# Last expert stage, last feed-forward and the opening of the last attention as one program of 24 blocks

## The chip, the cores and the metric

The kernel runs on the 8 cores of one Trainium2 chip. The batch of 32 sequences is cut in eight, and each core computes its 4 sequences alone, with no exchange between cores. A core has five engines that run side by side and meet at semaphores: TensorE (PE, with its weight loads PEld), VectorE (DVE), ScalarE (ACT), GpSimd (POOL) and SyncE (SP, which here only issues transfers). The metric is the time on the device of the slowest core, in microseconds (us).

## What is computed

An input of 32 x 256 tokens of 128 features goes through four levels. Each level is: half a feed-forward, an attention, half a feed-forward, all on normed tokens and added to the running `x`. What matters here is the end of level 2 and the beginning of level 3:

```python
    x = x + _L2_attn_ref(_layernorm(x, axis=-1), L2_attn_W_qkv)
    x = x + 0.5 * _L2_ffn_ref(_layernorm(x, axis=-1), L2_ffn_Wr, L2_ffn_Wg, L2_ffn_Wu, L2_ffn_Wd, L2_ffn_Sg, L2_ffn_Su, L2_ffn_Sd)
    x = x + 0.5 * _L3_ffn_ref(_layernorm(x, axis=-1), L3_ffn_w_gate, L3_ffn_w_up, L3_ffn_w_down)
    x = x + _L3_attn_ref(_layernorm(x, axis=-1), L3_attn_w_qkv, L3_attn_b_qkv, L3_attn_w_out, L3_attn_b_out)
    x = x + 0.5 * _L3_ffn_ref(_layernorm(x, axis=-1), L3_ffn_w_gate, L3_ffn_w_up, L3_ffn_w_down)
```

`_L2_ffn_ref` is a mixture of experts: a softmax over 16 experts, the best two kept as weights, every expert a gated unit `silu(x Wg) * (x Wu)` of 64 hidden features, and one shared expert of 128. `_L3_ffn_ref` is a gated unit with 384 hidden features, that is three blocks of 128:

```python
        gate = jnp.einsum('bsd,hd->bsh', x, wg)
        up = jnp.einsum('bsd,hd->bsh', x, wu)
        h = jax.nn.silu(gate) * up
        return jnp.einsum('bsh,dh->bsd', h, wd)
```

`_L3_attn_ref` makes positive features of queries and keys, rotates them, and divides two products of them, one of the rotated and one of the plain features:

```python
        q = jax.nn.elu(q) + 1
        k = jax.nn.elu(k) + 1
        rot_q = apply_rope(q)
        rot_k = apply_rope(k)
        attn_num = jnp.einsum('bhid,bhjd->bhij', rot_q, rot_k)
        attn_denom = jnp.einsum('bhid,bhjd->bhij', q, k)
        attn_weights = attn_num / attn_denom
        out = jnp.einsum('bhij,bhjd->bhid', attn_weights, v)
```

## The kernel before

A core holds its 1024 tokens as 8 tiles of 128 tokens in `x_all`. The kernel is a row of 12 stages; each is one program for the five engines, written out by hand (`nc.Block()`), with semaphores (`Signal`) between the engines. Every engine runs its own list in order, so an instruction that waits holds all that stand behind it. At the end of a stage all five engines, SyncE among them, meet before the next one begins.

The feed-forward stages take the tokens in two halves of 4 tiles (512 tokens). For each half `norm_stats` takes means and variances on VectorE, `norm_pool` the power on GpSimd, and `norm_apply` writes the normed tokens `xn` on VectorE; TensorE turns them (`turn_tokens` or `turn_next`, into PSUM bank 0), ScalarE copies them to `ffn_xT`.

- Stage 8 (`ffn2`) is the experts: 9 items per half, each two experts at once, the ninth the shared one. An item is `pair` on TensorE (the routing weights spread by `pick`, then gate and up), a tanh and a copy on ScalarE, two passes on VectorE (gate), one multiplication by the weights on GpSimd, and `down` on TensorE, which stands two items later in TensorE's list. While a half's items run, the other half is normed and routed (`Route2`).
- Stage 9 (`ffn3`) is the last level's feed-forward: 3 items per half, alike but with no routing. Its first half is normed and turned inside stage 8's second half, its second half inside stage 9.
- Stage 10 (`att3`) is the last attention, in four turns, one for each sequence `t` (2 tiles). Before the turns it opens: for t = 0 and t = 1, `turn_tokens`, `project` (queries and keys), `linear` and `exponentials` (ScalarE), `features`, `swap` (TensorE) and `turn_swapped`, `times_cosine`, `rotate`. Plain features (kind 0) and rotated ones (kind 1) are each cut into three bf16 parts (`round_first`, `cut_rest`, `round_second`, `cut_last`). SyncE writes the parts to DRAM (`write`) and reads them back as rows of 72 (`read`, 6 transfers for each half of the heads). Then `denominators` (products of kind 0) and `numerators` (kind 1) follow on TensorE. In each turn ScalarE takes logarithm and exponential of a denominator, and VectorE computes `miss` and `w`.
- Stage 11 is the same feed-forward as stage 9 once more.

```python
        stages = [ffn0, att0, ffn0, ffn1, att1, ffn1, ffn2, att2, ffn2, ffn3, att3, ffn3]
```

## Time and profile before

| what | us |
|---|---|
| median of 3 runs | 832.86 (830.14 to 834.37) |
| the profiled execution, its own time | 833.01 |
| its span on the slowest core, core 3 | 831.1 |
| span of the fastest core, core 1 | 819.4 |

All places in time below are those of core 3, in us from the start of its span; 1.9 us of the execution's own time lie outside the span. Busy shares over the whole span: PE 81%, PEld 54%, DVE 59%, ACT 39%, POOL 25%. The mean granted clock of TensorE is 0.873 on this core. A line such as L1007 is a line of the kernel; a helper's line is shared by all stages that call it. Stage 8 begins at 557.95, stage 9 at 626.25, stage 10 at 645.47 and stage 11 at 805.95.

### The profile page before, as it was taken

What the parts mean: (1) busy time and instruction counts of PE and PEld (TensorE: products, weight loads), DVE (VectorE), ACT (ScalarE), POOL (GpSimd) and SP (SyncE); (2) the same over time, 40 slices, a digit from 0 to 9 for tenths busy, and PEclk for the clock granted to TensorE, in tenths of its full rate; (3) what the DMA queues carried; (4) which work ended last, traced back from release to release, by engine and by line L of the source; (5) the groups of instructions that cost most, each with busy time, mean ns of one, the idle gap of its engine ahead of it and who ended that gap; (6) DMA issues with size and microseconds to landing.
All of it is one profiled execution on the core that took longest, in us unless ns stands there. A gap on an engine that the chain in (4) does not pass through costs nothing. (4 is left out here: it accounts for less than half of the span.)

```text
span 831.1 us, 16313 instructions; the slowest of 8 cores (819.4 to 831.1 us)
## 1 busy us (share of the span) xinstructions
PE 672.6 (81%) x6600; PEld 447.3 (54%) x6600; DVE 487.9 (59%) x1113; ACT 322.6 (39%) x677; POOL 206.3 (25%) x179
## 2 busy tenths in 40 slices
PE   3599999756779898989897988759898358787777
PEld 2377767535647676767675545634565124333334
DVE  5376757457534353434254774446657268989955
ACT  1066656500035353434000322313231459588641
POOL 1223014106101010101000423003240245665430
PEclk9999999955899999999577999869999557689779
DMA  3710000000000000000000000000000232223200
GB/s 105 229 59 3 2 2 3 1 8 32 1 2 3 3 3 2 2 2 3 2 1 0 1 1 0 1 0 1 2 0 1 60 111 87 96 90 103 65 1 25
DMA packets 16234, 23.06 MB, mean 28 GB/s; under 512 B 1776, under 2 KB 12400, under 8 KB 16032
## 3 DMA queue, kind: packets, MB, share of 16 engines
q1 hardware_dynamic: 15104, 21.50, 8.6%
q8 instruction: 52, 0.85, 0.4%
q10 hardware_dynamic: 1056, 0.52, 0.2%
q14 instruction: 22, 0.18, 0.1%
HBM read 18.35 MB, written 3.67 MB: 26 GB/s over the span
## 5 line engine op out<-in xcount | busy, mean ns | idle before, releaser
L2059 PE MATMUL bank<-att_q_rows,att_k_rows 72*128 72x256 bf16 x256 | 48.9, 330 | 33.8 <-DVE att_miss L1828 18.0
L962 POOL TENSOR_TENSOR ffn_hid<-ffn_hid,ffn_share 128x512 f32<-128x512 f32 x32 | 40.7, 1270 | 111.3 <-DVE ffn_hid L922 111.2
L976 ACT ACTIVATE ffn_th<-bank 128x512 f32<-128x512 f32 x36 | 21.6, 599 | 103.7 <-PE bank L1026 103.7
L2059 PEld LDWEIGHTS bank<-att_q_rows,att_k_rows 72*128 72x128 bf16 x256 | 24.5, 112 | 65.8 <-DVE att_miss L1828 22.0
L1531 ACT ACTIVATE att_prob<-bank,att_low 128x256 f32<-128x256 f32 x128 | 50.2, 476 | 23.3 <-DVE att_low L1421 20.4
L1879 POOL TENSOR_TENSOR att_w<-att_miss,att_w 128x512 f32<-128x512 f32 x32 | 45.0, 1407 | 57.2 <-ACT att_miss L1984 34.1
L843 PE MATMUL bank<-wt,ffn_own 128*128 128x128 f32 x256 | 47.5, 352 | 14.0 <-DVE ffn_own L765 14.0
L1421 DVE TENSOR_REDUCE att_low<-bank 128x4 f32<-128x1024 f32 x32 | 39.2, 1224 | 27.7 <-PE bank L1608 27.6
L843 PEld LDWEIGHTS bank<-wt,ffn_own 128*128 128x128 f32 x256 | 42.6, 255 | 21.0 <-DVE ffn_own L765 18.4
L920 DVE SCALAR_TENSOR_TENSOR ffn_hid<-ffn_th,bank 128x512 f32<-128x512 f32 x36 | 24.6, 684 | 43.2 <-ACT ffn_th L976 43.1
L2276 POOL TENSOR_TENSOR att_moved<-att_masked,att_low 128x408 f32<-128x408 f32 x16 | 13.9, 868 | 141.5 <-DVE att_low L2227 141.5
L1007 PEld LDWEIGHTS bank<-wd,ffn_hid 128*128 128x128 f32 x288 | 37.7, 194 | 15.5 <-issue 13.9
L2095 PE MATMUL bank<-att_w,att_v 128*32 128x256 f32 x256 | 43.3, 470 | 2.8 <-POOL att_w L1879 1.5
L1835 DVE TENSOR_TENSOR att_w<-bank,att_inv 128x512 f32<-128x512 f32 x64 | 41.0, 684 | 6.3 <-PE bank L2059 6.3
L417 ACT COPY ffn_xT<-bank 128x512 f32<-128x512 f32 x16 | 9.4, 587 | 87.1 <-PE bank L376 63.2
L1828 DVE TENSOR_TENSOR att_miss<-bank,att_inv 128x512 f32<-128x512 f32 x64 | 41.1, 684 | 3.2 <-ACT att_inv L1998 3.2
L1602 PE MATMUL bank<-att_k,att_q_heads 64*64 64x256 f32 x512 | 41.1, 398 | 1.2 <-issue 1.0
L376 PE MATMUL bank<-const,xn 128*128 128x128 f32 x68 | 17.2, 357 | 28.0 <-DVE xn L351 16.2
L2410 PE MATMUL bank<-mix,prob_spread 128*102 128x128 f32 x256 | 33.1, 285 | 7.5 <-DVE prob_spread L2247 7.5
L1007 PE MATMUL bank<-wd,ffn_hid 128*128 128x128 f32 x288 | 38.6, 279 | 0.6 <-DVE ffn_hid L922 0.3
L1025 PE MATMUL bank<-ffn_xT,wg 128*128 128x512 f32 x64 | 37.5, 669 | 0.0
L1994 ACT ACTIVATE att_inv<-bank 128x512 f32<-128x512 f32 x64 | 34.7, 599 | 6.5 <-PE bank L2059 5.9
(320 smaller groups left out, 1490.5 us busy)
## 6 DMA issues: line engine op xcount, KB each, us to landing
att_q_rows<-parts_dram SPq DMA_DIRECT2D x48, 96.0 KB
att_k_rows<-parts_dram SPq DMA_DIRECT2D x48, 96.0 KB
parts_dram<-att_parts SPq DMA_DIRECT2D x8, 384.0 KB, 3.2
wqkv<-in_L_attn_w_qkv_dram SPq DMA_DIRECT2D x1, 1536.0 KB, 11.3
const<-in_const_dram SPq DMA_DIRECT2D x1, 588.0 KB, 5.1
wd<-in_L_ffn_Wd_dram SPq DMA_DIRECT2D x1, 576.0 KB, 8.7
ffn_raw_int<-in_ffn_w_dram SPq DMA_DIRECT2D x1, 576.0 KB, 4.4
x_all<-in_L_attn_x_dram ACTq DMA_DIRECT2D x2, 256.0 KB, 5.1
```

What stands on the lines that cost most here:

```text
L843: last = pe.matmul(acc[:, k * P:(k + 1) * P], own[:, e % OWN, k * P:(k + 1) * P], g["wt"][:, WE1 + e, :], start=(e == 0 and k == 0), stop= ...
L962: pool.tensor_tensor(h, h, share[:, j % 2, :], ALU.mult).then_inc(hid_ready.sem, 1)
L1007: last = pe.matmul(acc[:, k * P:(k + 1) * P], hid[:, j % HID, k * P:(k + 1) * P], g["wd2"][:, j, :], start=(j == 0 and k == 0), stop=(j == ...
L1025: pe.matmul(gb[j % 2][:, :], wg, xT[:, t, :], start=True, stop=True)
L1421: dve.tensor_reduce(low[:, u % 2, :], unit_b[u % 2].rearrange("p half two c -> p (half two) c"), AX.X, ALU.max, negate=True).then_inc(low_ ...
L1531: last = act.activation(prob[:, u % 2, two, half, :], unit_b[u % 2][:, half, two, :], ACT.Exp, bias=low[:, u % 2, 2 * half + two:2 * half ...
L1602: pe.matmul(unit_b[u % 2][cols, half, two, :], q_heads[rows, t % 2, 4 * u + 2 * two + m, :, :].rearrange("p h i -> p (h i)"), k[rows, t % ...
L1828: dve.tensor_tensor(miss[:, n % 4, :], den_b[n % DEN][:, :], inv[:, n % 4, :], ALU.mult).then_inc(missed.sem, 1)
L1835: dve.tensor_tensor(flat(w[:, n % 6]), num_b[e][:, :], inv[:, n % 4, :], ALU.mult).then_inc(roughed.sem, 1)
L1879: pool.tensor_tensor(flat(w[:, n % 6]), miss[:, n % 4, :], flat(w[:, n % 6]), ALU.mult).then_inc(w_pool.sem, 1)
L2059: last = pe.matmul(banks[e][:, j * S:(j + 1) * S], k_rows[:, kind, 2 * p + e, j * P:(j + 1) * P], q_rows[:, kind, 2 * p + e, :], start=Tru ...
L2095: last = pe.matmul(o_b[32 * grp:32 * grp + 32, 0:S], v[:, t % 2, j, at:at + 32], w[:, (2 * n + e) % 6, j, :], start=(m == 0 and j == 0), s ...
```

## The change

Stages 8, 9 and the opening of stage 10 become the first of two programs inside `att3`. `STAGES` leaves out 8 and 9. The new program has 24 items, numbered n = 0 to 23, in the order of `last_items`: the first half's 9 expert items (0 to 8), four expert items of the second half (9 to 12), the 3 feed-forward items of the first half (13 to 15), the second half's other five expert items (16 to 20), and its 3 feed-forward items (21 to 23). `LAST_R0`, `LAST_Q0`, `LAST_R1` and `LAST_Q1` are 8, 15, 20 and 23, the last item of each group. The hidden tiles have 4 buffers in place of 3. Half by half the results are added (`add_half`), normed (`norms[1]` for the first half's feed-forward, `norms[2]` for the attention's tokens of t = 0 and 1, `norms[3]` for the second half's feed-forward) and turned. The opening's steps for t = 0 and t = 1 stand between the items from n = 19 on; some of them moved from VectorE to GpSimd. The first reads of rows (`read` for kind 0 and 1, first half of the heads) are issued by SyncE inside this program; all later ones, and the table load of ScalarE for logarithm and exponential, stand in the second program, which is the four turns as before.

```diff
-STAGES = list(range(12))
+STAGES = [0, 1, 2, 3, 4, 5, 6, 7, 10, 11]
...
+def last_items():
+    routed = lambda half, a, z: [("experts", half, j) for j in range(a, z)]
+    plain = lambda half: [("plain", half, j) for j in range(3)]
+    return routed(0, 0, 9) + routed(1, 0, 4) + plain(0) + routed(1, 4, 9) + plain(1)
...
+                def gate(n):
+                    stage, half, j = items[n]
+                    dve.wait_ge(tanhed.sem, n + 1)
...
+                def add_half(half, last, acc):
+                    dve.wait_ge(hid_used.sem, last + 1)
...
+                for n in range(len(items)):
+                    gate(n)
+                    if n == 0:
+                        norm_stats(dve, g, norms[0], None, 1)
+                    if n == 1:
+                        norm_apply(dve, g, norms[0], None, 1)
...
+                    if n == LAST_R0 + 1:
+                        add_half(0, LAST_R0, o_b)
+                        norm_stats(dve, g, norms[1], None, 0)
+                    if n == LAST_R0 + 2:
+                        norm_apply(dve, g, norms[1], None, 0)
+                    if n == LAST_Q0 + 1:
+                        add_half(0, LAST_Q0, turned)
+                        norm_stats(dve, g, norms[2], None, 0)
+                    if n == LAST_Q0 + 2:
+                        norm_apply(dve, g, norms[2], None, 0)
+                    if n == LAST_R1:
+                        features(dve, 0)
+                        add_half(1, LAST_R1, o_b)
+                        norm_stats(dve, g, norms[3], None, 1)
+                        turn_swapped(dve, 0)
+                        norm_apply(dve, g, norms[3], None, 1)
+                        cut_rest(dve, 0, 0)
+                        cut_last(dve, 0, 0)
+                    if n == LAST_R1 + 2:
+                        dve.wait_ge(s["cleared"].sem, 2)
+                        values_in(dve, 0)
...
+                add_half(1, LAST_Q1, o_b)
+                turn_swapped(dve, 1)
...
+                times_cosine(pool, 0)
+                norm_pool(pool, g, norms[3], None)
+                rotate(pool, 0)
+                cut_rest(pool, 0, 1)
+                pool.wait_ge(split.sem, split.at(0, 1))
+                cut_last(pool, 0, 1)
+                features(pool, 1)
+                times_cosine(pool, 1)
+                cut_rest(pool, 1, 0)
+                rotate(pool, 1)
+            @block.sync
+            def _(sp):
+                write(sp, 0, 0)
+                read(sp, 0, 0, 0)
+                write(sp, 0, 1)
+                read(sp, 0, 1, 0)
+            @block.scalar
+            def _(act):
+                for n in range(len(items)):
+                    act.wait_ge(pair_ps.sem, n + 1)
+                    if n >= 2:
+                        act.wait_ge(gated.sem, n - 1)
...
+                    if has_share[n]:
+                        at = shares[n]
+                        if at >= 2:
+                            act.wait_ge(hid_ready.sem, at - 1)
+                        act.copy(share[:, at % 2, :], share_b[at % 2][:, :]).then_inc(share_ready.sem, 1)
...
+                    if n == LAST_R0 + 3:
+                        plain_in(act, 0)
+                    if n == LAST_Q0 + 3:
+                        act.wait_ge(s["xT_ps"].sem, 2)
+                        act.copy(xT[:, 0:2, :].rearrange("p t i -> p (t i)"), turned[:, :]).then_inc(s["xT_ready"].sem, 2)
+                    if n == LAST_R1 - 1:
+                        linear(act, 0)
+                        exponentials(act, 0)
+                    if n == LAST_R1:
+                        round_first(act, 0, 0)
+                        plain_in(act, 1)
+                        round_second(act, 0, 0)
+                    if n == LAST_R1 + 1:
+                        linear(act, 1)
+                        exponentials(act, 1)
+                    if n == LAST_R1 + 2:
+                        round_first(act, 0, 1)
+                round_second(act, 0, 1)
+                round_first(act, 1, 0)
...
+                for n in range(len(items)):
+                    if n == LAST_R0 + 4:
+                        turn_next(pe, g, norms[1], turned, plain_ps)
+                    if n == LAST_Q0 + 4:
+                        turn_next(pe, g, norms[2], turned, s["xT_ps"], 2)
+                    if n == LAST_R1 + 1:
+                        down(n - 2)
+                        swap(pe, 0)
+                        down(n - 1)
+                        pe.wait_ge(s["swapped"].sem, 1)
+                        turn_next(pe, g, norms[3], turned, plain_ps)
+                    pair(n)
+                    if n >= 2 and n - 2 not in (LAST_R1 - 1, LAST_R1):
+                        down(n - 2)
...
+                    if n == LAST_R1 - 1:
+                        project(pe, 0)
+                    if n == LAST_R1 + 1:
+                        project(pe, 1)
+                    if n == LAST_R1 + 2:
+                        project_values(pe, 0)
+                down(len(items) - 2)
+                down(len(items) - 1)
+                pe.wait_ge(gated.sem, len(items))
+                denominators(pe, 0, 0)
+                denominators(pe, 0, 1)
+                pe.wait_ge(s["v_ready"].sem, 1)
+                swap(pe, 1)
...
-                x_in(0)
-                linear(0)
-                exponentials(0)
-                for kind in range(2):
-                    round_first(0, kind)
-                    round_second(0, kind)
...
-                for t in range(2):
-                    if t >= 1:
-                        pe.wait_ge(s["swapped"].sem, s["swapped"].at(t - 1, 1))
-                    turn_tokens(pe, g, ln, turned, s["xT_ps"], t)
-                    project(t)
-                    swap(t)
-                denominators(0, 0)
-                denominators(0, 1)
-                pe.wait_ge(s["cleared"].sem, 2)
-                project_values(0)
```

TensorE, the end of the feed-forward and the opening of the attention before (`ffn_9` is stage 9, `att_10` stage 10; L1127 and L1128 are gate and up, L1137 the down products, L376 turns tokens, L2042 is `project`, L2047 `swap`, L2059 the row products, L2053 `project_values`):

```order
L1137 MATMUL bank<-wt,ffn_9_hid 128x128 x12
L1077 UNCONDITIONAL_BRANCH
L2037 UNCONDITIONAL_BRANCH
L376 MATMUL bank<-const,xn 128x128 x2
L2042 MATMUL bank<-att_10_xT,wqkv 128x256 x2
L2047 MATMUL bank<-att_10_feat,const 128x512
L376 MATMUL bank<-const,xn 128x128 x2
L2042 MATMUL bank<-att_10_xT,wqkv 128x256 x2
L2047 MATMUL bank<-att_10_feat,const 128x512
L2059 MATMUL bank<-att_10_q_rows,att_10_k_rows 128x256 x8
L2053 MATMUL bank<-wqkv,att_10_xT 128x128 x2
```

The same work now, from item 20 on (L2107 and L2108 are gate and up, L2084 `down`, L415 turns the tokens of `norms[3]`, L1884 `project`, L1889 `swap`, L1898 `project_values`, L1904 the row products):

```order
L2084 MATMUL bank<-wd,att_10_hid 128x128 x8
L1889 MATMUL bank<-att_10_feat,const 128x512
L2084 MATMUL bank<-wd,att_10_hid 128x128 x4
L415 MATMUL bank<-const,xn 128x128 x4
L2107 MATMUL bank<-ffn_xT,wt 128x512
L2108 MATMUL bank<-ffn_xT,wt 128x512
L1884 MATMUL bank<-att_10_xT,wqkv 128x256 x2
L2107 MATMUL bank<-ffn_xT,wt 128x512
L2108 MATMUL bank<-ffn_xT,wt 128x512
L1898 MATMUL bank<-wqkv,att_10_xT 128x128 x2
```

`project` for t = 1 and `project_values` moved between the second half's feed-forward items, and `swap` for t = 0 stands between the last two expert `down` products; behind these rows come item 23's pair, three `down` products, the first row products and `swap` for t = 1.

TensorE before in stage 8's second half, from item 11's pair on (`ffn_8`; L1022 is the product with `pick`, L1025 and L1026 gate and up, L1007 `down`, L404 turns the first half's normed tokens; the last row is item 13's):

```order
L1022 MATMUL bank<-wT,pick 128x512
L1025 MATMUL bank<-ffn_xT,wg 128x512
L1026 MATMUL bank<-ffn_xT,wu 128x512
L1007 MATMUL bank<-wd,ffn_8_hid 128x128 x4
L1022 MATMUL bank<-wT,pick 128x512
L1025 MATMUL bank<-ffn_xT,wg 128x512
L1026 MATMUL bank<-ffn_xT,wu 128x512
L1007 MATMUL bank<-wd,ffn_8_hid 128x128 x4
L404 MATMUL bank<-const,xn 128x128 x4
L1022 MATMUL bank<-wT,pick 128x512
```

The same stretch now, from item 10's pair on (L2102 is the product with `pick`; the last row is item 12's):

```order
L2102 MATMUL bank<-wT,pick 128x512
L2107 MATMUL bank<-ffn_xT,wg 128x512
L2108 MATMUL bank<-ffn_xT,wu 128x512
L2084 MATMUL bank<-wd,att_10_hid 128x128 x4
L2102 MATMUL bank<-wT,pick 128x512
L2107 MATMUL bank<-ffn_xT,wg 128x512
L2108 MATMUL bank<-ffn_xT,wu 128x512
L2084 MATMUL bank<-wd,att_10_hid 128x128 x4
L415 MATMUL bank<-const,xn 128x128 x4
L2102 MATMUL bank<-wT,pick 128x512
```

Before, the first half's last `down` product stood ahead of item 9's pair, and the turning of its normed tokens (L404) behind item 12's pair. Now that last product is the first L2084 row, behind item 10's pair, and the turning (L415) has moved ahead of item 12's pair. The same form stands again before item 19, for the attention's tokens.

## Rows read from the trace of the kernel before

**Rows 1.** Busy time of each engine in two stretches, with TensorE's clock and transfers.

```profile
626.00:645.50 19.50, 17.13 (x76) 10.63 (x77) 14.58 (x42) 4.09 (x8) 2.04 (x3) 1.00 0.00 1
645.50:673.70 28.20, 11.49 (x28) 5.33 (x28) 7.75 (x14) 15.15 (x29) 7.11 (x5) 0.54 0.25 74
```

**Rows 2.** Timeline of TensorE in stage 8: start, length, what, idle time before.

```profile
588.84 0.66 PE L562 MATMUL bank<-const,parts 128*128 128x128 f32 x4 [2.31 <-DVE parts L557]
...
590.51 1.91 PE L1026 MATMUL bank<-ffn_xT,sgu 128*128 128x512 f32 x2
...
592.22 3.50 PE L1007 MATMUL bank<-wd,ffn_hid 128*128 128x128 f32 x24
...
613.31 0.39 PE L1022 MATMUL bank<-wT,pick 48*128 48x512 bf16 x1
...
615.45 1.05 PE L1007 MATMUL bank<-wd,ffn_hid 128*128 128x128 f32 x8
...
616.44 0.39 PE L1022 MATMUL bank<-wT,pick 48*128 48x512 bf16 x1
```

**Rows 3.** Timeline, stages 8 and 9: one gate pass and the steps of norms.

```profile
603.37 2.06 DVE L351 TENSOR_SCALAR xn<-x_all,ffn_next_mean,ffn_next_rstd 128x128 f32<-128x128 f32 x4
...
616.28 0.69 DVE L920 SCALAR_TENSOR_TENSOR ffn_hid<-ffn_th,bank 128x512 f32<-128x512 f32 x1 [1.71 <-ACT ffn_th L976]
...
624.67 0.69 DVE L943 TENSOR_TENSOR x_all<-bank,x_all 128x512 f32<-128x512 f32 x1 [1.25 <-PE bank L1007]
...
626.38 0.87 DVE L328 BATCH_NORM_STATS2 ffn_stats<-x_all 128x6 f32<-128x128 f32 x4 [1.01 <-PEq L185]
...
628.28 1.01 POOL L366 TENSOR_TENSOR ffn_rstd<-ffn_var,power 128x4 f32<-128x4 f32 x1 [6.11 <-DVE ffn_var L339]
...
630.23 1.11 DVE L351 TENSOR_SCALAR xn<-x_all,ffn_mean,ffn_rstd 128x128 f32<-128x128 f32 x4
```

**Rows 4.** Timeline of stage 10's opening: features, swap, parts, transfers.

```profile
648.66 0.47 ACT L1956 ACTIVATE att_lin<-bank,col 128x256 f32<-128x256 f32 x1 [1.52 <-PE bank L2042]
...
650.93 0.69 DVE L1767 TENSOR_TENSOR att_feat<-att_lin,att_neg 128x512 f32<-128x512 f32 x1 [5.32 <-ACT att_neg L1962]
...
651.67 2.07 PE L2047 MATMUL bank<-att_feat,const 128*128 128x512 f32 x2 [3.05 <-DVE att_feat L1767]
...
655.10 0.40 SPq L1914 DMA_DIRECT2D parts_dram<-att_parts  x1
...
657.08 0.62 ACT L1975 CAST att_parts<-att_left 128x512 bf16<-128x512 f32 x1 [0.76 <-DVE att_left L1782]
...
657.90 0.80 SPq L1928 DMA_DIRECT2D att_q_rows<-parts_dram  x1
...
661.54 0.65 SPq L1930 DMA_DIRECT2D att_k_rows<-parts_dram  x1
...
665.01 1.15 POOL L1782 TENSOR_TENSOR att_left<-att_feat,att_parts 128x512 f32<-128x512 f32 x1
```

**Rows 5.** Timeline from the end of stage 9 to the first weights.

```profile
644.00 0.69 DVE L1094 TENSOR_TENSOR x_all<-bank,x_all 128x512 f32<-128x512 f32 x1 [1.25 <-PE bank L1137]
...
645.47 1.28 ACT L2021 ACT_TABLE_LOAD   x1 [4.49 <-PEq L185]
...
667.25 1.08 ACT L1994 ACTIVATE att_inv<-bank 128x512 f32<-128x512 f32 x2 [2.90 <-PE bank L2059]
...
669.37 1.28 DVE L1828 TENSOR_TENSOR att_miss<-bank,att_inv 128x512 f32<-128x512 f32 x2
...
673.75 1.89 PE L2059 MATMUL bank<-att_q_rows,att_k_rows 72*128 72x256 bf16 x8 [4.89 <-DMA att_k_rows<-parts_dram]
...
674.82 1.29 DVE L1835 TENSOR_TENSOR att_w<-bank,att_inv 128x512 f32<-128x512 f32 x2 [4.17 <-PE bank L2059]
```

**Rows 6.** Timeline, start of stage 11: TensorE after idle time, and the first tanh.

```profile
805.99 2.05 PE L1127 MATMUL bank<-ffn_xT,wt 128*128 128x512 f32 x2 [1.49 <-PEq L185]
...
809.78 0.60 ACT L1111 ACTIVATE ffn_th<-bank 128x512 f32<-128x512 f32 x1 [2.54 <-PE bank L1128]
```

More of the change, by code:

```diff
@@ L1753, in att3 @@
         flat = lambda a: a.rearrange("p a i -> p (a i)")
+        HID = 4
+        items = last_items()
+        has_share = [stage == "experts" and j < 8 for stage, half, j in items]
+        shares = [sum(has_share[:n]) for n in range(len(items) + 1)]
+        ends = {n: order for order, n in enumerate(n for n in range(len(items)) if items[n][2] == (8 if items[n][0] == "experts" else 2))}
+        LAST_R0, LAST_Q0, LAST_R1, LAST_Q1 = sorted(ends)
+        th = sb(pre + "th", [P, 2, 4 * P])
+        share = sb(pre + "share", [P, 2, 4 * P])
+        hid = sb(pre + "hid", [P, HID, 4 * P])
+        way = Route2(nc, g, sb, pre + "way_")
+        pair_ps, tanhed, gated, hid_used, share_ready, hid_ready, half_added = (
+            Signal(nc, pre + n) for n in ("pair_ps", "tanhed", "gated", "hid_used", "share_ready", "hid_ready", "half_added"))
+        gating = Signal(nc, pre + "gating", len(items))
+        plain_ps, plain_ready = Signal(nc, pre + "plain_ps"), Signal(nc, pre + "plain_ready")
+        norms = [{"next": next_parts(nc, g, sb, pre + f"norm{n}_")} for n in range(4)]
+        for n in range(1, 4):
+            norms[n]["next"]["x_done"] = (half_added.sem, n)
+        gate_b, up_b, share_b = g["bank"][2:4], g["bank"][4:6], g["bank"][6:8]
         def head(p, e):
@@ new lines, in round_second, with plain_in, project @@
+        def round_second(act, t, kind):
+            act.wait_ge(rest.sem, rest.at(t, kind + 1))
+            act.copy(parts[:, kind, :, 1, :], left[:, kind, :, :]).then_inc(rounded2.sem, 1)
+        def plain_in(act, half):
+            act.wait_ge(plain_ps.sem, half + 1)
+            act.copy(g["ffn_xT"][:, half, :], turned[:, :]).then_inc(plain_ready.sem, 1)
+        def project(pe, t):
+            pe.wait_ge(s["xT_ready"].sem, s["xT_ready"].at(t, 1))
+            for a in range(2):
+                last = pe.matmul(turned[:, a * S:(a + 1) * S], g["wqkv3"][:, a * P:(a + 1) * P], xT[:, t, :], start=True, stop=True)
+            last.then_inc(s["qk_ps"].sem, 1)
@@ new lines, in swap, with project_values @@
+        def swap(pe, t):
+            pe.wait_ge(s["feat_ready"].sem, s["feat_ready"].at(t, 1))
+            pe.matmul(turned[:, :], c("swap"), flat(feat[:, :, :]), start=True, stop=True).then_inc(s["swap_ps"].sem, 1)
+        def project_values(pe, t):
+            if t == 0:
+                pe.wait_ge(s["lin_ready"].sem, s["lin_ready"].at(1, 1))
+            else:
+                pe.wait_ge(s["swapped"].sem, s["swapped"].at(min(t + 1, NB - 1), 1))
+            for n in range(N):
+                last = pe.matmul(turned[:, n * P:(n + 1) * P], xT[:, t, n * P:(n + 1) * P], g["wqkv3"][:, 2 * P:3 * P], start=True, stop=True)
+            last.then_inc(s["v_ps"].sem, 1)
@@ L1973, in round_second @@
-                def round_second(t, kind):
-                    act.wait_ge(rest.sem, rest.at(t, kind + 1))
-                    act.copy(parts[:, kind, :, 1, :], left[:, kind, :, :]).then_inc(rounded2.sem, 1)
                 def out_in(t):
```

310 lines of the change are left out of this document (184 added, 126 removed).

## The prediction

> **What bounds the kernel now.** I read the stages first, by their windows, then the timeline at the joints, since the whole page only says that TensorE is busy 81% of the span, which is a mean over stages with different limits. In stage 8 TensorE is the bound: from one product with `pick` to the next it takes 613.31 to 616.44, 3.13 us, of which 2.14 are the pair and 0.99 the `down` product, and it never waits [rows 2]. Stage 9 is the same with TensorE busy 17.1 of 19.5 us at the full clock; but the next stretch, the opening of stage 10, lasts 28.2 us in which TensorE works 11.5, at a granted clock of 0.54 (almost all of it the lower of its two levels, 1.2 of 2.4 GHz), and ScalarE, the busiest, 15.2 [rows 1]. There nothing is a bound by its amount of work: it is a chain of single steps handed from engine to engine. Its end is the first weights `w` at 674.82 [rows 5], from which on the turns run as a steady loop that the change does not touch. So the question is one number: when does the first `w` start? All that stands behind it moves along with it.
>
> The link to time: the profiled execution took 833.01 us, its span 831.1; the median of the runs is 832.86, 0.15 below. I sum on the profiled one's axis, where the anchor is 592.22, when TensorE starts the first half's last three `down` products [rows 2]. Up to there old and new lists are alike, the stall for the routing weights (2.31 idle) included.
>
> **What is removed.** Two stage ends: after stage 9 the last add ends at 644.69 and the next stage starts at 645.47, so 0.8 us for one meeting of the engines [rows 5]; the other costs as much, with about 1 us of drained pipeline beside it. And most of the 30 us from 644.7 to 674.8, as the opening's steps lie between items. No item, transfer or norm is gone: the saving is only what can be overlapped, and each overlap has to be paid where VectorE, serial and in order, holds TensorE.
>
> **First stall, item 12.** TensorE does `down` 6 to 9 and pairs 9 to 11: 4 x 0.99 + 3 x 2.14 = 10.4, so it is at the turning of the normed tokens at 602.6. The result of the first half is complete one `down` earlier in the list than that, after 3 x 0.99 + 2 x 2.14 = 7.3, at 599.5. Then VectorE: add 0.7, statistics 1.9 (626.38 to the power on GpSimd at 628.28), the gate passes of item 10, 2 x 0.7, which cover the power (1.01), then `norm_apply`. That has two prices: 1.11 alone, 2.06 when GpSimd multiplies at the same time [rows 3]; GpSimd's multiplication follows each gate, so I take 2.06. With 0.35 for the last tile's turning and the hand-offs: 6.4, at 605.9. TensorE has 0.66 of turning to do in these 3.3 us [rows 2], so it stands 2.7. Before, the add came at the end of the half with pairs 9 to 11 behind it, and the same norm was hidden.
>
> **What a stall does to the clock.** After 2.31 us idle the up product of item 8 took 1.91 [rows 2], where half of a pair without `pick` is about 0.9: 1.0 lost. The new stall is in two pieces, before and after the first tiles are turned. Nothing in the rows has just that form: the bounds are 0 and 1.0, and I take 0.5. TensorE goes on at 606.4.
>
> **Second stall, item 19.** A feed-forward item has no product with `pick` (0.39): its pair is 1.75. From item 12's pair to `down` 15: 3 x 2.14 + 3 x 1.75 + 6 x 0.99 = 17.6, 624.0. Same form as before: TensorE arrives 3.1 later, the normed tokens 6.4 later, again 2.7 of standing and 0.5 of clock: 630.9. So the two cost 6.4 together, which stage 8 and 9 did not have.
>
> **Third stall, items 20 and 21, the big one.** Pair 19 and `down` 17: 3.1; `project` for t = 0 about 0.8, half a pair: 634.8. ScalarE's four `linear` passes and the exponential take 2.3 (648.66 to 650.93 [rows 4]), then tanh 20 (0.6), gate 1.4, `features` 0.7 on VectorE: 639.9. `swap` took 2.07 at the low clock [rows 4]; at full clock half of it, 1.0: 640.9. Its price is bounded by these two; the idle time ahead of it is 1.4 us, short of the 2.31 above, so I take 1.0. Then the last expert `down`, 641.9. Behind it add 0.7, statistics 1.9, power 1.0 with a hand-off of 0.15, `norm_apply` 2.06 (GpSimd rotates at that time), turning 0.35, ScalarE's copy with hand-off 0.7: 6.9, at 648.8. TensorE has stood about 5 us by then.
>
> **The tail.** Pair 21 starts after idle time. At stage 11's start such a pair took from 805.99 until tanh could start at 809.78, 3.8 us [rows 6]: 652.6. Behind it `project` for t = 1 at the low clock 1.4 (my estimate, from half of a low pair less its delay): 654.0. `linear` and exponential for t = 1, 2.3: 656.3. Now ScalarE has tanh 22 ahead of the rounding of the rotated features (0.6 + 0.62): 657.5; cut on GpSimd 1.15, second rounding 0.62, cut 1.15, with hand-offs 3.1: 660.6 [rows 4]. Tanh 23 stands ahead of the second rounding too, but its pair follows `project_values` and ends at 658.2, early enough. SyncE writes and reads: 2.8 from write to first read, 4.3 for six reads (657.90 to 661.54 + 0.65) [rows 4]: 667.7. As SyncE has these in its list of this program, the meeting of the engines waits for it: + 0.8, 668.5. Now ScalarE loads its table, 1.28: 669.8. From the first logarithms to `miss` it was 667.25 to 669.37, 2.1, and `miss` takes 1.28 [rows 5]: 673.2. The numerators' rows are there by then: the last read is issued at 667.0, and even if it takes as long to land as the whole set to be issued (4.3) it is in at 671.3, before the exponentials end.
>
> **The sum.** First `w` at 673.2 instead of 674.82: 1.6 us less, 831.4. Of the 30 us opening, the tail from 660.6 is left (12.6), the stalls take 6.4 and about 5, and low clock, `swap` and copies the rest. What was hidden in the opening before and is now in the path: the table load, which stood beside the first turning, and logarithm, exponential and `miss` of the first heads, which VectorE had done by 670.6, long before the numerators came at 673.75 [rows 5]. That is 4.7 given back by the place of the stage end alone.
>
> **Rivals.**
> *Cheaper stalls.* `norm_apply` at 1.11 three times instead of 2.06 (GpSimd has finished), and no clock loss: 3 x 0.95 + 2 x 0.5 = 3.9 less, 827.5. For it: a hand-off shifted by a microsecond would part the two. Against: both are released by the same gate pass, and two of two such norms in stage 8 took 2.06, only the ones beside no expert item 1.11 [rows 3]. 0.17.
> *The opening vanishes.* If none of the norms held TensorE, the list from 592.22 is 18 x 0.99 + 8 x 2.14 + 7 x 1.75 + 5 of turning, project and swap = 52, 644.5, and with the 12.6 of tail 657: 17 us less, 816. It needs the adds to be early, which the order contradicts. 0.04.
> *The clock stays down, slower.* TensorE is at 0.54 through the opening before [rows 1]. If the 1.4 us idle before `swap` and the 5 after it leave the low level until the end of item 23, `swap` costs 1.1 and `down` 20 1.0 more, pair 22 and `project_values` and pair 23 1.75 + 0.5 + 1.75. Then tanh 23, no longer early, sets the second rounding and all behind it: 4 + 2.1 = 6.1 more, 837.5, slower than before by 4.6. It decides from the point where pair 23 ends later than 658.8. For it: in stage 11 the low pair lasted until tanh at 809.78 [rows 6]. Against: pair 21 and `project` are 5 us of nearly unbroken work. 0.24.
> *A longer table switch.* The load's row comes after 4.49 us of idle time [rows 5], so a part ahead of the load would not show there; taken as long as the load, 1.28, it gives 832.7. Against: here too ScalarE is done before SyncE, so such a part would end in the wait for the meeting. 0.07. The Trainium skill, "ScalarE: Activation LUTs", section "What ACT_TABLE_LOAD costs", has beside 1.28 for the load another 1.38 of drain at every switch of the set of functions; by that page it would be an estimated 832.8.
> *The forecast*, 831.4 within about 3: 0.48.
>
> **The numbers.** A measurement of this kernel tells about 0.5%, 4.2 us, from no change, so faster means under 828.7 and slower over 837.0. Faster: most of the cheaper stalls, the vanishing, and 0.06 of the forecast's own spread: 0.25. Slower: 0.14 of the clock's rival and 0.06 of the forecast's spread, where I have set hand-offs too short: 0.2. Same: the rest of these and the longer switch, 0.55. The range runs from the cheaper stalls to the low clock, with 1 us for hand-offs on the lower side: 826.5 to 837.5. The likeliest case's own is 828.5 to 834.5.
>
> **What would show it.** Right: TensorE idle some 2.5 us ahead of L415 near items 12 and 19, and about 5 between the last expert `down` and the first L2107 of the second half's feed-forward; the first `w` (L2171) 81.0 us after the start of item 6's `down`, which is the anchor at 592.22, and the table load right ahead of the first logarithm with nothing beside it. Wrong: L362 at 1.1 us in those places; a granted clock near 1 through items 20 to 23, or near 0.5 through 22 and 23; the numerators waiting for rows instead of for ScalarE; or a turn loop that takes another time than 805.95 - 674.8, which I hold fixed.

## The result

| | before | changed |
|---|---|---|
| median of 20 runs each | 832.1 | 834.41 |
| profiled execution | 833.01 | 832.9 |
| opening, first product with `pick` to first `w`, mean of 8 cores | 116.1 | 116.8 and 118.0 (two profiles) |
| the same, smallest and largest of the cores | 115.4 and 116.9 | 112.8 and 119.0 |
| turns, first `w` to the start of the last add of outputs, mean of 8 cores | 130.9 | 131.1 and 131.8 |

The ratio of changed to before is 1.0037, with a 95% interval of 1.0025 to 1.0050: 3.1 us slower. Some executions of either kernel run a few per cent longer, with four or all of the cores at a lower clock, and the ratios and mean spans here leave them out. A second set of runs on one chip gave 1.0032 (1.0001 to 1.0063). I had forecast 1.5 us faster; both are inside the 0.5% that I had called no change, but the sign is wrong and the interval excludes my time.

The single profiled execution does not show this: core 3 ends at the same 831.1 us of span, and its first `w` stands 1.2 us earlier than before (its turns then took 1.2 us longer). First the trace's windows of the changed kernel on core 3, from TensorE's arrival at each stall (columns: stretch, its length, busy time and instructions of TensorE, weight loads, VectorE, ScalarE, GpSimd, then granted clock, transfer share, GB/s). They answer to the opening in [rows 1].

```profile
602.90:611.50 8.60, 6.63 (x20) 3.59 (x20) 5.19 (x10) 1.88 (x4) 3.11 (x3) 0.80 0.00 1
628.00:636.50 8.50, 6.54 (x22) 3.72 (x22) 4.91 (x10) 1.93 (x4) 3.15 (x3) 0.80 0.01 2
643.40:655.20 11.80, 5.91 (x14) 3.16 (x13) 6.48 (x19) 1.70 (x3) 2.24 (x2) 0.71 0.11 33
655.20:673.63 18.43, 10.05 (x51) 6.04 (x49) 6.93 (x13) 9.03 (x17) 7.18 (x6) 0.85 0.34 103
```

Of the 28.2 us at a clock of 0.54 the tail is left, at 0.85, and three stalls with a lowered clock in each. The first of them, on TensorE of core 3 (line numbers are those of the kernel shown, and shift by a few from one kernel to the next):

```profile
601.85 1.05 PE L2084 MATMUL bank<-wd,att_hid 128*128 128x128 f32 x8
604.00 0.33 PE L415 MATMUL bank<-const,xn 128*128 128x128 f32 x1 [1.10 <-DVE xn L362]
605.20 0.84 PE L415 MATMUL bank<-const,xn 128*128 128x128 f32 x3 [0.88 <-DVE xn L362]
605.98 0.39 PE L2102 MATMUL bank<-wT,pick 48*128 48x512 bf16 x1
606.29 1.62 PE L2107 MATMUL bank<-ffn_xT,wg 128*128 128x512 f32 x2
607.71 1.91 PE L2108 MATMUL bank<-ffn_xT,wu 128*128 128x512 f32 x2
609.42 1.43 PE L2084 MATMUL bank<-wd,att_hid 128*128 128x128 f32 x8
610.68 1.02 PE L2107 MATMUL bank<-ffn_xT,wt 128*128 128x512 f32 x2
```

TensorE stands twice, 1.10 and 0.88, and then three groups in a row are slow: 1.62, 1.91 and 1.43 where full clock gives 1.12, 1.02 and 1.05. The second stall, now on core 0:

```profile
623.65 0.33 PE L415 MATMUL bank<-const,xn 128*128 128x128 f32 x1 [1.09 <-DVE xn L362]
624.85 1.05 PE L415 MATMUL bank<-const,xn 128*128 128x128 f32 x3 [0.88 <-DVE xn L362]
625.83 0.60 PE L2102 MATMUL bank<-wT,pick 48*128 48x512 bf16 x1
626.37 2.07 PE L2107 MATMUL bank<-ffn_xT,wg 128*128 128x512 f32 x2
628.23 1.91 PE L2108 MATMUL bank<-ffn_xT,wu 128*128 128x512 f32 x2
629.94 1.86 PE L2084 MATMUL bank<-wd,att_hid 128*128 128x128 f32 x8
631.63 1.03 PE L1884 MATMUL bank<-att_xT,wqkv 128*128 128x256 f32 x4
```

To read the loss whole I take start to start, from the first turned tile to the first product behind the stall's item (here 623.65 to 631.63, 7.98). The shortest is 5.07, on core 4 at item 19, with everything at full clock; I take it as the time without loss for item 12 too. Over the 16 cores of two profiles item 12 takes 6.67 in the mean (15 of them 6.68 to 6.71): 1.6 lost. Item 19 takes 7.38 in the mean: ten cores near 8.0, five near 6.6, one 5.07, so 2.3 lost. That is 3.9 for the two, where my sum has 1.0.

The third stall and the tail, core 3 again; TensorE first, then SyncE's write and last read of the first program, ScalarE, the numerators, `miss` and `w` (they answer to [rows 4] and [rows 5]):

```profile
641.54 1.12 PE L1889 MATMUL bank<-att_feat,const 128*128 128x512 f32 x2 [1.35 <-DVE att_feat L1807]
642.50 1.05 PE L2084 MATMUL bank<-wd,att_hid 128*128 128x128 f32 x8
648.68 1.16 PE L415 MATMUL bank<-const,xn 128*128 128x128 f32 x4 [5.12 <-DVE xn L362]
650.60 2.05 PE L2107 MATMUL bank<-ffn_xT,wt 128*128 128x512 f32 x2 [0.77 <-ACT ffn_xT L1879]
652.44 1.91 PE L2108 MATMUL bank<-ffn_xT,wt 128*128 128x512 f32 x2
654.14 1.24 PE L1884 MATMUL bank<-att_xT,wqkv 128*128 128x256 f32 x4
```

```profile
661.94 0.37 SPq L1921 DMA_DIRECT2D parts_dram<-att_parts  x1
...
668.23 0.65 SPq L1937 DMA_DIRECT2D att_k_rows<-parts_dram  x1
669.50 1.28 ACT L2286 ACT_TABLE_LOAD   x1 [5.52 <-PEq L1940]
...
670.79 1.09 ACT L2259 ACTIVATE att_inv<-bank 128x512 f32<-128x512 f32 x2
...
671.51 1.04 PE L1904 MATMUL bank<-att_q_rows,att_k_rows 72*128 72x256 bf16 x4 [6.95 <-DMA att_k_rows<-parts_dram]
...
672.42 1.29 DVE L2164 TENSOR_TENSOR att_miss<-bank,att_inv 128x512 f32<-128x512 f32 x2 [7.13 <-ACT att_inv L2263]
...
673.63 1.28 DVE L2171 TENSOR_TENSOR att_w<-bank,att_inv 128x512 f32<-128x512 f32 x2
```

### The profile page after: what moved, and what is told of

It reads as the page before. It is cut to its first block and busy times, and to the rows that moved or that the text cites. A ratio compares the mean times of both kernels' runs of the same rounds, so it can differ in the third digit from the quotient of the medians.

```text
span 831.1 us, 16291 instructions; the slowest of 8 cores (817.5 to 831.1 us)
## 1 busy us (share of the span) xinstructions
PE 674.4 (81%) x6600; PEld 449.3 (54%) x6600; DVE 487.3 (59%) x1109; ACT 321.9 (39%) x676; POOL 210.1 (25%) x183
## 5 line engine op out<-in xcount | busy, mean ns | idle before, releaser
L1904 PE MATMUL bank<-att_q_rows,att_k_rows 72*128 72x256 bf16 x256 | 48.3, 327 | 36.3 <-DVE att_miss L2164 19.3
L1904 PEld LDWEIGHTS bank<-att_q_rows,att_k_rows 72*128 72x128 bf16 x256 | 24.2, 111 | 67.3 <-DVE att_miss L2164 23.2
L2041 ACT ACTIVATE att_th<-bank 128x512 f32<-128x512 f32 x24 | 14.3, 595 | 61.2 <-PE bank L2108 61.2
L2263 ACT ACTIVATE att_inv<-att_inv 128x512 f32<-128x512 f32 x64 | 37.1, 640 | 0.0
L2429 DVE COPY att_v<-bank 102x512 f32<-102x512 f32 x16 | 11.1, 692 | 43.4 <-PE bank L2597 43.4
L1949 DVE SCALAR_TENSOR_TENSOR att_hid<-att_th,bank 128x512 f32<-128x512 f32 x24 | 16.5, 685 | 33.7 <-ACT att_th L2041 33.7
L2620 PEld LDWEIGHTS bank<-mix,prob_spread 128*102 128x102 f32 x256 | 30.4, 176 | 9.3 <-DVE prob_spread L2457 8.8
L1633 PE MATMUL bank<-const,att_prob 128*128 128x128 f32 x256 | 34.9, 279 | 0.3 <-ACT att_probT L1531 0.3
L2540 ACT COPY att_mixed<-bank 102x512 f32<-102x512 f32 x32 | 18.7, 585 | 42.0 <-PE bank L2620 38.3
```

Source lines behind the costliest of these rows:

```text
L1633: last = pe.transpose(flip_b[two][:, (2 * j + half) * P:(2 * j + half + 1) * P], prob[:, u % 2, two, half, j * P:(j + 1) * P], c("ident"))
L1904: last = pe.matmul(banks[e][:, j * S:(j + 1) * S], k_rows[:, kind, 2 * p + e, j * P:(j + 1) * P], q_rows[:, kind, 2 * p + e, :], start=Tru ...
L2263: act.activation(inv[:, n % 4, :], inv[:, n % 4, :], ACT.Exp, scale=-1.0).then_inc(inverted.sem, 1)
L2620: last = pe.matmul(mix_b[half][0:BK, (u % 4) * P:(u % 4 + 1) * P], prob[:, u * BK:(u + 1) * BK], g["mix"][:, :, :].rearrange("p g i -> p ( ...
```

## The experiments

"Opening" is the mean of the 8 cores as in the table above, "12" and "19" the start-to-start time at these items (8 cores; 5.07 without loss), "tail" the time from the first program's last write to the first `w`. In the two profiles of the changed kernel the mean tail is 11.9. Three kinds of rows do not compare with 5.07: where the turnings stand behind the pair (1.9 and 1.8), the stretch holds no pair; where products are added between the tiles (5.16), it holds these too; with GpSimd kept apart the tokens come faster.

| kernel | ratio to before (95%) | opening | 12 | 19 | tail |
|---|---|---|---|---|---|
| changed, again | 1.0032 (1.0001 to 1.0063) | 117.96 | 6.69 | 7.65 | 11.98 |
| later turnings | 0.9947 (0.9920 to 0.9973) | 110.75 | 1.91 | 1.81 | 11.76 |
| both pieces filled | 0.9961 (0.9939 to 0.9983) | 112.65 | 5.16 | 5.16 | 11.77 |
| gap between tiles filled | 0.9973 (0.9941 to 1.0006) | 114.49 | 6.00 | 5.16 | 12.01 |
| head filled | 0.9998 (0.9965 to 1.0031) | 115.37 | 6.69 | 5.07 | 11.99 |
| GpSimd kept apart | 0.9936 (0.9916 to 0.9957) | 109.72 | 4.06 | 4.12 | 11.82 |
| reads after the meeting | 1.0049 (1.0027 to 1.0072) | 119.98 | 6.69 | 7.99 | 13.51 |
| early table load | 1.0009 (0.9986 to 1.0033) | 117.30 | 6.69 | 7.99 | 10.81 |
| later turnings, item 21 filled | 0.9910 (0.9876 to 0.9943) | 108.47 | 1.91 | 1.82 | 12.06 |
| best | 0.9893 (0.9866 to 0.9919) | 106.38 | 1.91 | 1.82 | 10.74 |
| far | 0.9850 (0.9793 to 0.9908) | 103.47 | 1.91 | 1.81 | 10.78 |

**The changed kernel again.**

> The changed kernel once more, with a new profile, beside the kernel before on the same chip. Measured by the opening (from the first product with pick on the first half's routing weights to the first w, mean of the 8 cores; in the first profile 116.8 us changed, 116.1 before). Theory A (clock price): the two new stalls at items 12 and 19 cost about 2.0 us of idle time each, and behind it 1.5 to 2.7 us of low clock each on most cores, where I had priced 0.5; by it the mean opening comes out at 116.5 to 117.5 again, with single cores down to 113 where the clock did not fall, and the ratio at 1.002 to 1.005. Theory B (turns): the opening is as short as forecast on all cores and the turns behind it are longer by over 1 us in the mean of the 8 cores; then the opening would be 115 and the turns 132.

The opening is 117.96 and the turns 131.8: the first is above theory A's 116.5 to 117.5, the second near theory B's 132. The opening alone is longer in both profiles, as theory A says. The turns vary by 2 us between profiles (129.8 to 131.8 in the kernels here) without any change to them, so they don't show theory B; whether they add a few tenths stays open. On this chip the mean span over all cores is 825.1 before (30 runs) and 826.5 changed (10 runs): + 1.4, about the opening's + 1.3 (117.4 against 116.1). The slowest core went from 830.0 to 832.4, + 2.4: the core openings scatter with a standard deviation of 1.7 instead of 0.5, and the metric takes the largest of eight.

**Later turnings.**

```diff
                 for n in range(len(items)):
-                    if n == LAST_R0 + 4:
-                        turn_next(pe, g, norms[1], turned, plain_ps)
-                    if n == LAST_Q0 + 4:
-                        turn_next(pe, g, norms[2], turned, s["xT_ps"], 2)
...
                     pair(n)
+                    if n == LAST_R0 + 4:
+                        turn_next(pe, g, norms[1], turned, plain_ps)
+                    if n == LAST_Q0 + 4:
+                        turn_next(pe, g, norms[2], turned, s["xT_ps"], 2)
```

> The two turnings of normed tokens stand one place later in TensorE's list, behind pairs 12 and 19 instead of ahead of them; the copies on ScalarE follow. Each has 2.1 us of pair ahead of it now, which was the stall. Theory A: the idle time of 2.0 falls to under 0.5 at both places and the low clock behind it goes: 3 to 4 us less each, the mean opening at 109.5 to 111.5 and the time 5 to 8 us under the changed kernel, 0.6 to 0.9% faster than before. Theory B: only the idle time goes, 1.5 each, the mean opening at 113.5 to 114.

The opening is 110.75, 6.6 under the mean of the two changed profiles: both prices go at once, idle time and clock. The time is 0.5% under the kernel before, a little less than the 0.6 to 0.9% expected. TensorE of core 0 now waits 0.41 us for ScalarE's copy and nothing else at item 12:

```profile
595.50 1.02 PE L2108 MATMUL bank<-ffn_xT,wu 128*128 128x512 f32 x2
596.36 0.60 PE L415 MATMUL bank<-const,xn 128*128 128x128 f32 x4
596.80 1.06 PE L2084 MATMUL bank<-wd,att_hid 128*128 128x128 f32 x8
598.27 1.10 PE L2107 MATMUL bank<-ffn_xT,wt 128*128 128x512 f32 x2 [0.41 <-ACT ffn_xT L1879]
```

**Both pieces filled.** Unread products in the two places, nothing moved.

```diff
+                def turn_filled(ln, ps, signal, by=1):
+                    for k in range(HANDED):
+                        if k:
+                            pe.matmul(ps[:, k * P:(k + 1) * P], c("swap"), g["ffn_xT"][:, 1, 0:P], start=True, stop=True)
+                        pe.wait_ge(ln["next"]["xn_ready"].sem, k + 1)
...
                     if n == LAST_R0 + 4:
-                        turn_next(pe, g, norms[1], turned, plain_ps)
+                        fill(4 * P)
+                        turn_filled(norms[1], turned, plain_ps)
```

> Nothing is moved; TensorE gets products whose results nobody reads (one of 512 columns ahead of the first turned tile at items 12 and 19, one of 128 columns between the tiles), so that it works through both stalls. The tokens come no earlier. Theory A: the low clock behind items 12 and 19 goes, 1.5 to 2 us each, and the mean opening falls by 3 to 4, to 113 to 114; pairs 12 and 19 take 1.02 to 1.12 per product of 512 columns. Rival (the waiting itself is the whole price): no gain, perhaps 0.4 us later, the opening at 116.8 to 117.2.

Both places take 5.16 on all 8 cores, and the opening is 112.65, 4.7 under the changed kernel's mean, with 112.0 to 112.9 instead of 112.8 to 119.0. The tokens come no earlier and TensorE has more to do, so this gain is clock alone: 1.5 at item 12, 2.2 at item 19, 0.3 at item 8 (where two cores held the clock, which the filling can't have caused, as it stands behind it), and 0.7 behind item 19. The scatter of the cores goes too. So theory A's price is shown: 3.7 at the two items, and 4.7 in the opening, where I expected 3 to 4.

**Which piece?**

> The changed kernel with unread products of 128 columns between the four turned tiles at items 12 and 19, and nothing ahead of the first tile: the 1.1 us of idle time ahead of it stays, the 0.88 between the tiles is filled. In the run with GpSimd kept away from norm_apply TensorE also stood 1.09 us once at these places, and no product behind was slow. Theory A2 (it takes both pieces of idle time together): no low clock behind items 12 and 19, the mean opening at 112.5 to 113 as with both pieces filled. Rival (the first piece is enough, and in the run with GpSimd kept away something else kept the clock up): 116 to 118.

> The other half: one unread product of 512 columns ahead of the first turned tile at items 12 and 19, nothing between the tiles, so the 0.88 us there stays and the 1.1 goes. Theory A2: again no low clock, the mean opening at 112.5 to 113. Rival (the drip of single tiles is what brings the clock down): 115 to 118 here, and no loss in the other half.

Neither side of either expectation held as it stands. At item 19 either filling is enough (5.16 and 5.07 on all cores). At item 12 the head filled changes nothing (6.69), and the gap filled helps on four cores of eight (5.16) and not on the others (6.81 to 6.86). So it does take both pieces at item 19, but at item 12, which comes 15 us after the stall for the routing weights, less is enough: with the head filled TensorE stands only 0.23 and 0.88 there, and all eight cores lose 1.6. Why the two places differ stays open. TensorE of core 0 at item 12 with the gap filled (L2120 turns a tile, L2118 is the unread product):

```profile
598.48 0.33 PE L2120 MATMUL bank<-const,xn 128*128 128x128 f32 x1 [1.09 <-DVE xn L362]
598.64 0.39 PE L2118 MATMUL bank<-ffn_xT,const 128*128 128x128 f32 x2
599.68 0.33 PE L2120 MATMUL bank<-const,xn 128*128 128x128 f32 x1 [0.65 <-DVE xn L362]
...
600.92 1.95 PE L2107 MATMUL bank<-ffn_xT,wg 128*128 128x512 f32 x2
602.66 1.92 PE L2108 MATMUL bank<-ffn_xT,wu 128*128 128x512 f32 x2
```

A gap of 0.65 is left ahead of the second tile, since the unread product is shorter than the wait.

**GpSimd kept apart.**

```diff
                 for n in range(LAST_R1):
+                    if n == LAST_R0 + 2:
+                        pool.wait_ge(norms[1]["next"]["xn_ready"].sem, HANDED)
+                    if n == LAST_Q0 + 2:
+                        pool.wait_ge(norms[2]["next"]["xn_ready"].sem, HANDED)
...
+                pool.wait_ge(norms[3]["next"]["xn_ready"].sem, HANDED)
                 rotate(pool, 0)
```

> The changed kernel, only GpSimd waits: its multiplication of items 10 and 17 and the rotation of t = 0 come after the normed tokens are written, so it stands still while VectorE runs norm_apply. If the 2.06 us of norm_apply come from GpSimd working beside it, L362 now takes about 1.1 us at these three places, and the opening (mean of the 8 cores; 116.8 and 118.0 in two profiles of the changed kernel) falls by 0.95 each, 2.9 in all, to about 114.5; the low clock behind the stalls stays. Rival: the duration has nothing to do with GpSimd, L362 stays at 2.06 and the opening at 117 to 118.

`norm_apply` takes 1.1 at all three places, as expected, but the opening falls to 109.72, by 7.7 instead of 2.9, on all cores alike (109.5 to 110.1). The first two rows here are core 3 of the changed kernel, the others core 0 with GpSimd kept apart:

```profile
603.60 2.06 DVE L362 TENSOR_SCALAR xn<-x_all,att_norm_mean,att_norm_rstd 128x128 f32<-128x128 f32 x4
603.76 1.30 POOL L2010 TENSOR_TENSOR att_hid<-att_hid,att_share 128x512 f32<-128x512 f32 x1 [0.31 <-DVE att_hid L1951]
```

```profile
596.61 1.11 DVE L362 TENSOR_SCALAR xn<-x_all,att_norm_mean,att_norm_rstd 128x128 f32<-128x128 f32 x4
597.01 1.10 PE L415 MATMUL bank<-const,xn 128*128 128x128 f32 x4 [1.09 <-DVE xn L362]
...
598.04 0.39 PE L2107 MATMUL bank<-wT,pick 48*128 48x512 bf16 x1
598.35 1.12 PE L2112 MATMUL bank<-ffn_xT,wg 128*128 128x512 f32 x2
599.32 1.02 PE L2113 MATMUL bank<-ffn_xT,wu 128*128 128x512 f32 x2
600.17 1.05 PE L2089 MATMUL bank<-wd,att_hid 128*128 128x128 f32 x8
```

In the changed kernel GpSimd's multiplication runs from 603.76 to 605.06, the first tile's turning is at 604.00 and the second's at 605.20, right behind its end. So the extra 0.95 of `norm_apply` is one stop, after the first of its four tiles, as long as GpSimd works; it splits TensorE's stall in two. At the third place GpSimd's rotation starts first (647.19), the stop falls ahead of the first tile, and TensorE's 5.12 us of standing there are in one piece:

```profile
647.19 1.26 POOL L1816 TENSOR_TENSOR att_rot<-att_rot,att_part 128x512 f32<-128x512 f32 x1
647.25 2.05 DVE L362 TENSOR_SCALAR xn<-x_all,att_norm_mean,att_norm_rstd 128x128 f32<-128x128 f32 x4 [0.53 <-POOL att_norm_rstd L377]
```
The Trainium skill, "SBUF — State Buffer", section "Who interferes with whom", says that a `tensor_scalar` on VectorE can hold a pair of ports that GpSimd also uses, and that the later one is blocked until the other ends; the trace agrees, with the end of GpSimd's multiplication at 605.06 and the second tile's turning at 605.20. Kept apart, TensorE stands once, 1.09 us, and no product behind is slow on any core: item 12 takes 4.06 instead of 6.68, of which 1.0 is the earlier tokens and 1.6 the clock; item 19 takes 4.12 instead of 7.38, and the third stall is 4.19 idle instead of 5.12. Three waits on an engine with time to spare turn a kernel 0.4% slower than before into one 0.6% faster.

**Reads after the meeting.** The first half's rotated reads at the head of the second program.

```diff
                 write(sp, 0, 1)
-                read(sp, 0, 1, 0)
...
+                read(sp, 0, 1, 0)
                 for kind in range(2):
                     read(sp, 0, kind, 1)
```

> The six reads of the rotated features' first half stand at the head of the second program's SyncE list instead of at the end of the first one's, so the meeting of the engines need not wait for their issue (4.2 us from 664.7 to 668.9). Theory (SyncE's list sets the meeting): the table load starts at about 664 instead of 669.5, the numerators now wait for their rows until about 671.5 and the first w stands at about 672.3 instead of 673.6: 1 to 1.5 us less, and most of the 5 us is lost to the landing of the rows. Rival (another engine sets the meeting): no change within 0.3.

The tail is 13.51 instead of 11.9, 1.6 worse (the rest of the longer opening is clock: all eight cores had the full loss at item 19). Core 3:

```profile
656.47 0.38 SPq L1921 DMA_DIRECT2D parts_dram<-att_parts  x1
...
660.27 1.25 POOL L1816 TENSOR_TENSOR att_rot<-att_rot,att_part 128x512 f32<-128x512 f32 x1
661.83 0.68 SPq L1935 DMA_DIRECT2D att_q_rows<-parts_dram  x1
...
669.05 1.89 PE L1904 MATMUL bank<-att_q_rows,att_k_rows 72*128 72x256 bf16 x8 [9.95 <-DMA att_k_rows<-parts_dram]
```

GpSimd's rotation for t = 1 ends at 661.52 and now sets the meeting, 5.1 us behind the write; SyncE's reads had ended 6.9 behind it (668.88 against 661.94 in the changed kernel's tail above). So the meeting is less than 2 us earlier, and the reads go out 5.4 us behind the write instead of 2.8: the numerators wait for them. Neither the gain of 1 to 1.5 nor the rival's "no change" came; the rival was right that another engine sets the meeting, and I had overlooked GpSimd's list.

**Early table load.** The hand-written load moved from the second program to the end of ScalarE's first list.

> The changed kernel, only the table load of the logarithms stands at the end of ScalarE's first list, where ScalarE waits for the meeting of the engines for over 5 us anyway. By my sum the load lies on the path with its 1.28 us and nothing beside it, so the first logarithm starts 1.28 earlier and the first w 1.2 earlier: opening 116.2 in the mean of the 8 cores against 117.4 (two profiles), unless the rows of the numerators now come last; these came 0.9 us ahead of need, so at least 0.8 is left. Rival: some drain of about the same length still stands ahead of the first logarithm, gain below 0.3.

In the tail the write to the first logarithm shrinks from 9.06 (mean of two profiles) to 7.70, all of the 1.28; from the logarithm to `w` it is 3.11 instead of 2.84, since on seven of eight cores the numerators' rows now come last. So 1.1 is won in the tail. The opening as a whole (117.30, where I expected 116.2) hides it: in this execution all eight cores had the full 2.9 loss at item 19. The Trainium skill, "ScalarE: Activation LUTs", section "What ACT_TABLE_LOAD costs", has a drain of 1.38 beside the load; here moving the load takes 1.36 off, so no second part of that length was in the path.

**Item 21 filled, on top of the later turnings.** Five unread products of 512 columns ahead of `turn_next(norms[3])` and one of 256 behind it.

> On top of the later turnings (opening 110.75): products nobody reads fill TensorE while it stands for the last norm, five of 512 columns ahead of the turning at item 21 and one of 256 behind it. The tokens come no earlier. Theory A (clock price): pair 21 takes 2.0 instead of 3.8 us and project(1) 1.0 instead of 1.3 to 1.6, so about 2 us less in the opening, 108.6 to 109.2. Rival (pair 21 is not what ScalarE waits for): under 0.5 less.

The opening is 108.47, 2.3 less. From the turning to `project` it is 3.57 instead of 5.42, 1.9 less. So the low clock behind the long stall was priced rightly in my sum, at about 2.

**All together, and further.**

> All that should add up: later turnings, filled stall at item 21, table load in the first list, rotation of t = 0 behind the last norm_apply. From 110.75: 2 for the clock, 1.2 for the table, 0.95 for the norm: opening 106.5 to 107.5, time 1.2 to 1.5% under the kernel before. If GpSimd's list (which ended at 661.5 with the meeting at 662.2 in a core of the changed kernel) takes over as what the meeting waits for, the rotation's delay is lost again and the opening is 108.

The opening is 106.38 and the kernel 1.1% faster than before (1.2 to 1.5% expected). The case in which GpSimd's list sets the meeting did not come: in the changed kernel GpSimd ends 1.9 us ahead of SyncE's last read, and here still 1.0 to 1.6. The terms add: 2.3 for the clock, 0.94 for the norm (from `project` 0 to `project` 1 it takes 15.76 instead of 16.70), 1.3 in the tail.

> The best kernel so far (opening 106.4) with two more edits. The turning of the routing weights stands behind pair 8 instead of ahead of it: the 2.3 us of idle time there and the slow products behind it (1.0 to 2) go, 3.3 to 4.3 less. Around the meeting of the engines: features and first remainder of t = 1 on VectorE instead of GpSimd, the swap of t = 1 ahead of the denominators, and of the six last reads the three of k on ScalarE's queue: SyncE issues for 2.1 us less, so the meeting and the first w come 2 us earlier. Together 5.3 to 6.3: opening 100 to 101, time 1.7 to 1.9% under the kernel before. Rival for the second part: the rows of the numerators still land late (2.7 us behind the last issue), so that only 1 of the 2 us is won.

The opening is 103.47, short of the 100 to 101 expected; the kernel is 1.5% faster than before in the mean, but with an interval that overlaps that of the best one, so the gain over it is read from the opening alone. The routing weights' turning behind pair 8 gives all of it, 2.9 (3.3 to 4.3 expected). The edits around the meeting, taken together, give nothing in the tail (10.78 against 10.74). On core 4:

```profile
650.55 4.44 SPq L1935 DMA_DIRECT2D att_q_rows<-parts_dram  x4
650.56 2.96 ACTq L1937 DMA_DIRECT2D att_k_rows<-parts_dram  x3
...
656.58 1.68 PE L1904 MATMUL bank<-att_q_rows,att_k_rows 72*128 72x256 bf16 x7 [5.89 <-DMA att_k_rows<-parts_dram]
```

SyncE's three issues before the meeting still take 0.65 to 0.68 each and end at 652.64 (the fourth of its row belongs to the second program). ScalarE's three take 2.96, since its first takes 1.51 and the others 0.67 and 0.71, so they end at 653.52 and now set the meeting. The first logarithm comes 1.2 us sooner behind the write (6.64 against 7.81), but the rows come 3 us behind the last issue, so they are what the first `w` waits for. The rival for this part was right, and even its 1 us was not there.

## Why the prediction was wrong

- **Ends and overlap.** This was right. The opening lies between items as listed, and on core 3 the first `w` came 81.8 us after the anchor (forecast 81.0); its place was 673.63 against 673.2. Part of this nearness is luck: up to the last write that core ran 1.7 us late (70.1 behind the anchor against 68.4), and a tail 0.9 shorter than my sum gave half of it back.
- **Idle time at items 12 and 19.** My figure was too high: it was 1.98 each in two pieces, where I had 2.7, so 1.4 too much in all. The tokens came when I said (turned by 606.0 against 605.9); TensorE reached them 0.3 later than I had it, and the last tiles were turned at once.
- **The clock behind a stall.** This is the step that failed: the mechanism was in the sum, its size was not. I wrote "the bounds are 0 and 1.0, and I take 0.5". Measured: 1.6 and 2.3 in the mean, 3.9 instead of 1.0, above the upper bound. The evidence was in the window that I had read: behind the 2.31 us of [rows 2] the up product took 1.91, and I counted its 1.0 alone. The gate products ahead of it were slow too (1.39 against 1.12), in a row that [rows 2] leaves out, and so was the first `down` behind it:

```profile
589.33 1.39 PE L1025 MATMUL bank<-ffn_xT,sgu 128*128 128x512 f32 x2
```

In the changed kernel, from that stall to the next item it is 4.9 us on seven cores and 3.2 on core 4, where the clock held, so 1.7 was lost, not 1.0. With 2.9 more my 1.6 us of gain becomes 1.3 of loss, and the mean of the cores lost 1.4; that agreement is in part chance, since the idle time (1.4) and the tail (0.9) were put too high and other terms must have been too low.
- **`norm_apply` at 2.06.** This was right in size and cause at all three places, but I took it as 0.95 us more of the same wait. At items 12 and 19 it cuts the wait in two, and then the clock falls. In my rival of cheaper stalls the two were separate items worth 3.9; together they were worth 7.7.
- **Third stall and pair 21.** These were right: 5.12 against "about 5", `swap` 1.12 against 1.0, and 1.9 us of low clock. The slower rival did not come: items 22 and 23 ran at full clock.
- **The tail.** The order was right and the sum 0.9 too long (from write to first `w` 11.7 on core 3 against 12.6). The numerators did wait for rows, until 671.51, which I had said they would not; it held nothing up, since `miss` ran until 673.6.
- **The turns, held fixed.** On core 3 they took 1.2 us longer than before (from first `w` to the last add's start 130.9 against 129.7), which I had named as a sign of being wrong. In the mean of the cores it was 0.3 and 0.9 in the two profiles, inside the 2 us by which they vary without a change.
- **One core for eight.** I summed on core 3's axis, where the opening before was 116.87, 0.8 above the mean of the cores. There my sum was nearly met, on a core that lost 1.5 at item 19 and not 2.9. The time is that of the slowest of eight, and a loss that is 0, 1.5 or 2.9 from core to core can raise the slowest by more than the mean. It was 2.4 against 1.4 in the runs; that the scatter is the cause is argued, not shown.

## What to carry to other kernels

Price a stall of the tensor engine from start to start, over all groups until the next one at full speed, and against a core where the clock held; add it per stall, since those at items 8, 12 and 19 each paid it again. Look first at what shares a resource with the step that releases TensorE: three waits that hold GpSimd back for about 1 us each gave 7.7. And ahead of a meeting of the engines, read each engine's list to its end before moving one of them.

## What was not expected of the hardware

- One stall of 1.09 us cost no clock in 16 of 16 places (with GpSimd kept apart); 1.09 and 0.88 with one tile between cost 1.3 to 2.9 us in 31 of 32. The sum of the idle time does not settle it: 0.23 and 0.88 cost 1.6 at item 12 on all eight cores and nothing at item 19 (head filled). Five of 16 cores lost 1.5 at item 19 and ten 2.9, with the same program and the same waits.
- A single unread product of 512 columns, 0.9 us of TensorE's time, ahead of item 19's first tile ends in less time overall (mostly 8.0 or 6.6 down to 5.07); the same product at item 12 changed nothing.
- When ScalarE and SyncE issued side by side, ScalarE's first issue took 1.51 us and its next two 0.67 and 0.71, while SyncE's stayed at 0.65 to 0.68; whether the 1.51 comes from issuing side by side is not shown.
